# A graph-attention and mixture kernel: setup transfers spread over queues, moments two pairs ahead, first pair aggregated in fp32, maxima of pairs 1 and 2 later

### Which function is being tuned?

```python
# N = 6250 nodes, D = 256, 106250 edges sorted by dst, 4 heads of 64, 8 experts
def _L0_gnn_ref(feat, dist, W, w_att_src, w_att_dst, src, dst):   # feat = layernorm(x)
    ft = (feat @ W).reshape(n, H, OUT)
    e_src = jnp.sum(ft * w_att_src, axis=-1, keepdims=True)
    e_dst = jnp.sum(ft * w_att_dst, axis=-1, keepdims=True)
    e = e_src[src] + e_dst[dst]
    e = jnp.where(e >= 0, e, NEG_SLOPE * e)
    emax = jax.ops.segment_max(e, dst, num_segments=n)
    ex = jnp.exp(e - emax[dst])
    denom = jax.ops.segment_sum(ex, dst, num_segments=n)
    m = ft[src] * (ex / denom[dst] * dist)
    return jax.ops.segment_sum(m, dst, num_segments=n).reshape(n, H * OUT)

x = x + _L0_gnn_ref(_layernorm(x), ...)
x = x + _L0_ffn_ref(_layernorm(x), ...)   # softmax router; 8 experts, each two
                                          # batch-normed relu layers 256x256 and an output layer
```

### Which lines change?

- X comes in six groups of growing size instead of 25 pairs. The first two go on SyncE's queue. The other four, W, the attention vectors, the small parameters and then all expert weights go on ScalarE's queue, ahead of its first activation. SyncE's queue keeps the table stores; the first windows of edge indices go on GpSimd's queue.
- DVE computes the moments of a pair two pairs ahead of its normalisation, and PE's projections alternate between two pairs of PSUM banks. The index work and the batch-norm constants, which stood behind the pairs, are put between them.
- The first pair is aggregated by fp32 matmuls straight from the gathered rows, without the split in two parts. Its masks and maxima are done in a function of its own, `first`.
- The maxima of pairs 1 and 2, with all work of those pairs behind them, move 3 and 1 steps later; their two stages have 11 and 9 steps instead of 8. GpSimd's pacing of the gathers of pairs 1 and 2 has new lists.

```diff
+X_GROUPS = (0, 1, 2, 4, 8, 16, 25)
...
-def over_stages(pairs, body):
-
-    for n in range(-2, pairs):
-        f, g, a = (Pair(n + d) if 0 <= n + d < pairs else None for d in range(3))
-        body(f, g, a)
+def over_stages(pairs, first, body):
+
+    first(Pair(0))
+    for n in range(-1, pairs):
+        body(*(Pair(n + d) if 0 <= n + d < pairs else None for d in range(3)))
+
+
+def shift(g):
+
+    return {1: 3, 2: 1}.get(g.n, 0) if g is not None else 0
...
             load_x(sp, 0)
             load_x(sp, 1)
             sp.dma_start(dst_all[0:NT, :], dst.rearrange("(a b) -> a b", a=NT)).then_inc(p_all, 16)
...
-            over_pairs(4, NP, load_and_store)
...
+            over_pairs(0, LOW_AT, store_rows)
...
+            over_pairs(LOW_AT, NP, store_rows)
...
+            load_window(pool, Pair(0))
+            pool.wait_ge(low_stored, 32)
+            for u in range(2):
+                load_low(pool, Pair(0), u)
+            pool.wait_ge(t_stored[0], 16 * ((NP + 1) // 2))
+            pool.wait_ge(t_stored[1], 16 * (NP // 2))
...
+            second = [None, None] + released((
+                (carry_ready, 1, 1), (logit_ready, 1, 1), (ex_ready, 1, 3), (msg_ready, 1, 2), (msg_ready, 2, 2), (msg_ready, 3, 2),
+                (onehot_ready, 5, 2), (msg_ready, 4, 2), (var_ready, 1, 3), (onehot_ready, 7, 2), (var_ready, 2, 2), (xn_ready, 2, 1),
+                (xT_ready, 1, 3), (rexp_ready, 1, 2), (h1_kept, 2, 2), (h2_kept, 1, 2), (h1_kept, 3, 2)))
...
-                if not g.begins(1):
-                    pe.wait_ge(t_rows, g.n * 2)
+                if not g.begins(2):
+                    pe.wait_ge(t_rows, (g.n - 1) * 2)
...
-                        mm = pe.matmul(bankE[u][0:NT, 0:ROWX], xT[:, g.par, c, u, :], wx[:, c, :],
+                        mm = pe.matmul(t_bank[g.par][u][0:NT, 0:ROWX], xT[:, g.par, c, u, :], wx[:, c, :],
...
-                pe.wait_ge(lo_ready, g.n * CHUNKS + c + 1)
+                if g.begins(1):
+                    pe.wait_ge(msg_ready, c + 1)
+                    u, cols = c // 2, (c % 2) * TC
+                    for t in range(TC):
+                        mm = pe.matmul(bankE[u][0:NT, 0:ROW], onehot[:, c, t, :].bitcast(F32), gath[:, g.slot(u), cols + t, :],
+                                       start=(cols + t == 0), stop=(cols + t == TE - 1))
+                    mm.then_inc(agg_done, 1)
+                    return
...
-                for s in range(EX):
-                    if f is not None:
+                for s in range(EX + d):
+                    run = f is not None and s < EX
+                    if run:
                         layer1(f, s, nothing)
...
-                    if g is not None and 2 <= s < 2 + CHUNKS:
-                        aggregate(g, s - 2)
+                    if g is not None and 2 + d <= s < 2 + d + CHUNKS:
+                        aggregate(g, s - 2 - d)
...
+            load_x(act, 2)
+            load_x(act, 3)
...
+            load_x(act, 4)
+            load_x(act, 5)
+            for buf, dram in ((w1, W1), (w2, W2), (wo, Wo)):
+                act.dma_start(buf[:], dram.rearrange("e (c k) n -> k (e c) n", k=P)).then_inc(weights_in, 16)
...
-            act.wait_ge(win_in[1], PER_WIN)
-            for buf, dram in ((w1, W1), (w2, W2), (wo, Wo)):
-                act.dma_start(buf[:], dram.rearrange("e (c k) n -> k (e c) n", k=P)).then_inc(weights_in, 16)
...
             def normalise(g):
                 moments(g)
-                norm(g + -1)
+                norm(g + -2)
```

More of the change, by code:

```diff
@@ L32 @@
 RING = 2
+LOW_AT = 12
+NORMS = 4
 SLOTS = 4
@@ L69, in over_pairs, with late @@
         body(Pair(n))
-def over_stages(pairs, body):
-    for n in range(-2, pairs):
-        f, g, a = (Pair(n + d) if 0 <= n + d < pairs else None for d in range(3))
-        body(f, g, a)
+def over_stages(pairs, first, body):
[4 more added lines that the diff above has]
+    return {1: 3, 2: 1}.get(g.n, 0) if g is not None else 0
+def late(g):
+    return g is not None and shift(g) > 0
 def before(f, s, steps):
@@ L218, in gnn_ffn_kernel @@
             sem("wx_ready"), sem("bn_turned"), sem("bn_sum"), sem("bn_root"), sem("bn_ready"))
-        t_x = [sem("t_x0"), sem("t_x1")]
+        t_x = [sem(f"t_x{i}") for i in range(len(X_GROUPS) - 1)]
         t_var, t_std, t_norm, t_turned, t_xT, t_ft, t_rows = (
@@ L337, in gnn_ffn_kernel, with load_x, load_window @@
         PER_ROWS = 16 * TE
+        def load_x(eng, k):
+            lo, hi = X_GROUPS[k:k + 2]
+            if hi <= 2:
+                target = x_first[0:NT, lo, :, :]
+            else:
+                target = x_all[0:NT, (lo - 2) * 2 * D:(hi - 2) * 2 * D].rearrange("p (k d) -> p k d", d=D)
+            eng.dma_start(target, x.rearrange("(k p) d -> p k d", p=NT)[:, lo * 2:hi * 2, :]).then_inc(t_x[k], 16)
+        def load_window(eng, g):
+            for u in range(2):
+                first = eng.value_load(plan_i[0:1, bass.ds(g.tile(u), 1)], min_val=0, max_val=E)
+                for buf, dram, off in ((src_win, src_pad.bitcast(U32), 0), (dst_win, dst_pad, 1), (dist_win, dist_pad, 0)):
+                    eng.dma_start(buf[:, g.win, u, :], dram[bass.ds(first + off, WIN)].rearrange("(p t) -> p t", t=TE)
+                                  ).then_inc(win_first if g.begins(1) else win_in[g.win], 16)
@@ new lines, in window_here, with load_low @@
+        def window_here(eng, g):
+            if g.begins(1):
+                eng.wait_ge(win_first, PER_WIN)
+            else:
+                eng.wait_ge(win_in[g.win], (g.n // WINS + (g.win > 0)) * PER_WIN)
+        def load_low(eng, a, u):
+            first = eng.value_load(plan_i[0:1, bass.ds(a.tile(u), 1)], min_val=0, max_val=E)
+            eng.dma_start(onehot_t[:, u, :], dst_low[bass.ds(first, WIN)].rearrange("(a t) -> a t", a=1).broadcast_to([P, WIN])
+                          ).then_inc(low_first if a.begins(1) else dst_low_in[u], 16)
@@ L398, in path @@
                 sp.wait_ge(gp_plan, 1)
+                sp.nop().then_inc(setup_done, 1)
             general(sp, path)
[L401 to L407, removed]
             def load_res(g):
@@ L412, in load_dst_low @@
             def load_dst_low(a, u):
[L414 to L418, removed]
+                sp.wait_ge(edge_done, a.tile(u) - 1)
+                load_low(sp, a, u)
             def store(f):
@@ L444, in body @@
                     load_dst_low(a + 1, 1)
-            over_stages(NP, body)
+            over_stages(NP, first, body)
             store(Pair(NP - 1))
@@ L510, in path, with released @@
                     pool.nop().then_inc(tile_go, 1)
+                pool.wait_ge(setup_done, 1)
             general(pool, path)
-            pool.wait_ge(setup_done, 1)
+            load_window(pool, Pair(0))
+            pool.wait_ge(low_stored, 32)
+            for u in range(2):
+                load_low(pool, Pair(0), u)
+            pool.wait_ge(t_stored[0], 16 * ((NP + 1) // 2))
+            pool.wait_ge(t_stored[1], 16 * (NP // 2))
+            def released(events):
+                return [(sem, count) if r == 0 else None for sem, count, rows in events for r in range(rows)]
@@ L515, in pace @@
+            early = {0: {}, 1: dict(enumerate(second)), 2: dict(enumerate(third))}
+            assert len(second) == len(third) == 2 * TE
             def pace(g, row):
-                if g.begins(1):
+                if g.n in early:
+                    event = early[g.n].get(row)
+                    if event is not None:
+                        pool.wait_ge(*event)
                     return
[L519 to L545, removed]
@@ L546, in pace @@
-                if r or not rows:
+                f, step, kind, r = Pair(g.n - 3), FROM, 0, row
+                while r >= BEHIND[step % EX][kind]:
+                    r -= BEHIND[step % EX][kind]
+                    step, kind = (step, kind + 1) if kind < 3 else (step + 1, 0)
+                f, step = f + step // EX, step % EX
+                if r:
                     return
@@ L550, in pace @@
                     pool.wait_ge(h1_done, at + 1)
-                elif kind == 1 and at >= 1:
+                elif kind == 1:
                     pool.wait_ge(h2_done, at)
-                elif kind == 2 and at >= 2:
+                elif kind == 2:
                     pool.wait_ge(y_done, at - 1)
-                elif kind == 3:
+                elif not f.begins(1):
                     pool.wait_ge(agg_done, (f.n + 1) * CHUNKS + step - 1)
             def gather(g):
-                pool.wait_ge(win_in[g.win], (g.n // WINS + 1) * PER_WIN)
+                window_here(pool, g)
                 for u in range(2):
-                    if g.tile(u) >= SLOTS:
-                        pool.wait_ge(lo_ready, 2 * (g.tile(u) - SLOTS + 1))
+                    if g.n == 2:
+                        pool.wait_ge(agg_done, 2 * u + 2)
+                    elif g.n > 2:
+                        pool.wait_ge(lo_ready, 2 * (g.tile(u) - SLOTS - 1))
```

(194 more changed lines are left out.)

283 lines of the change are left out of this document (133 added, 150 removed).

### What does the profiler show before the change?

The page is one execution under the profiler, slowest core; times in us unless marked ns, Lnnn a source line. Parts: engine busy times, 40 slices in busy tenths (PEclk is TensorE's granted clock), DMA queues, the critical chain, the costliest instruction groups (busy, mean ns, idle before and its releaser), DMA issues.

```text
span 1706.2 us, 23915 instructions
## 1 busy us (share of the span) xinstructions
PE 1501.1 (88%) x8358; PEld 1294.4 (76%) x8358; DVE 1218.4 (71%) x2207; ACT 780.1 (46%) x1353; POOL 1034.6 (61%) x926
## 2 busy tenths in 40 slices
PE   2653036899999999999999999999999999999998
PEld 1442034788888888888888888888888888888887
DVE  3334156777787779777978787878787878797751
ACT  1331013455455455445555555545545554555553
POOL 1001766776777677667777776677777777777100
PEclk9887556999999999999999999999999999999999
DMA  3333933434434343434344434343444344433000
GB/s 121 104 106 96 287 93 102 122 106 113 120 105 122 111 119 108 121 109 125 103 123 115 122 100 126 107 127 103 126 113 125 102 125 114 122 103 107 25 1 13
DMA packets 106040, 187.48 MB, mean 110 GB/s; under 512 B 38454, under 2 KB 70475, under 8 KB 105890
## 3 DMA queue, kind: packets, MB, share of 16 engines
q0 software_dynamic: 43664, 121.77, 25.5%
q1 hardware_dynamic: 55264, 57.76, 11.1%
q10 hardware_dynamic: 6992, 6.42, 1.3%
HBM read 172.72 MB, written 14.42 MB: 110 GB/s over the span
## 4 chain that ended last, share of the span: by engine, by line
PE 65%; DVE 10%; issue 8%; DMA 6%; ACT 5%; another core or an unknown queue 5%; SPq 0%; POOL 0%; DVEq 0%; ACTq 0%
PE bankH L701 32%; PE bankY L730 15%; PE bankE L661 6%; PE bankE L660 6%; DMA gath<-in_x 5%; ACT h L894 2%; ACT msg_hi L866 2%; PE bankB L646 2%; PE bankE L596 1%; DVE x L1348 1%; DVE msg_lo L1279 1%; DVE onehot L1237 1%; DVE gath L1273 1%; DMA x_res<-in_x 1%
## 5 line engine op out<-in xcount | busy, mean ns | idle before, releaser
L565 POOL DMA_INDIRECT gath<-table,src_win x900 | 1027.2, 1141 | 533.2 <-issue 255.8
L894 ACT ACTIVATE h<-bankH,bn_shift,bn_scale 128x250 f32<-128x250 f32 x800 | 400.3, 554 | 443.8 <-PE bankH L701 314.7
L701 PE MATMUL bankH<-h,w 128*128 128x250 f32 x1600 | 450.2, 401 | 12.4 <-ACT h L894 11.9
L730 PE MATMUL bankY<-wo,h 128*125 128x256 f32 x1600 | 380.0, 380 | 8.1 <-DVE x L1348 8.1
L701 PE MATMUL bankH<-xT,w 128*128 128x250 f32 x1600 | 377.9, 379 | 0.9 <-ACT h L894 0.9
L1279 DVE TENSOR_TENSOR msg_lo<-gath,msg_hi 128x2340 fp32r<-128x2340 f32 x100 | 259.5, 2595 | 117.6 <-ACT msg_hi L866 77.3
L730 PEld LDWEIGHTS bankY<-wo,h 128*125 128x125 f32 x1600 | 297.0, 188 | 50.6 <-issue 9.2
L866 ACT ACTIVATE msg_hi<-gath 128x2340 fp32r<-128x2340 f32 x100 | 215.3, 2153 | 240.3 <-DVE gath L1273 123.4
L701 PEld LDWEIGHTS bankH<-xT,w 128*128 128x128 f32 x1600 | 296.1, 192 | 31.8 <-ACT h L894 0.9
L701 PEld LDWEIGHTS bankH<-h,w 128*128 128x128 f32 x1600 | 277.6, 199 | 37.2 <-issue 20.2
L660 PE MATMUL bankE<-msg_hi,onehot 128*125 128x260 f32 x900 | 245.2, 309 | 20.4 <-DVE msg_lo L1279 17.5
(11 more groups left out here) (164 smaller groups left out, 874.5 us busy)
## 6 DMA issues: line engine op xcount, KB each, us to landing
onehot_t<-dst_low SPq DMA_DIRECT2D x50, 576.0 KB
gath<-table,src_win POOLq DMA_INDIRECT x900
x_res<-in_x SPq DMA_DIRECT2D x27, 250.0 KB
table<-gath SPq DMA_DIRECT2D x25, 253.9 KB
out<-x SPq DMA_DIRECT2D x25, 250.0 KB
gath<-in_x SPq DMA_DIRECT2D x23, 250.0 KB
w<-in_L_ffn_W ACTq DMA_DIRECT2D x2, 2048.0 KB
wo<-in_L_ffn_Wo ACTq DMA_DIRECT2D x1, 2048.0 KB
```

The lines of the kernel that those rows point to most:

```text
L565: pool.indirect_dma_start(gath[:, g.slot(u), t, :], None, table, bass.IndirectOffsetOnAxis(src_win[:, g.win, u, t:t + 1], 0)).then_inc(row ...
L701: mm = pe.matmul(target[:, hc * 2 * NT:(hc + 1) * 2 * NT], weights[:, e * KC + c, hc * P:(hc + 1) * P], operand(c), start=(c == 0), stop=( ...
L730: mm = pe.matmul(bankY[0:NT, u * D:(u + 1) * D], h2[:, e % 2, c, u, :], wo[:, e * KC + c, :], start=(c == 0), stop=(c == KC - 1))
L894: ins = act.activation(target[:, e % 2, hc, :, :].rearrange("p u n -> p (u n)"), source[:, hc * 2 * NT:(hc + 1) * 2 * NT], ACT.Relu, bias= ...
```

### How fast was the old version?

| what | value |
|---|---|
| time, median of 3 runs | 1710.11 us (1708.05 to 1710.91) |
| the profiled execution's own time | 1707.86 us |
| its span in the profile | 1706.2 us |
| PE busy | 1501.1 us, 88% of the span |
| DVE / ACT / POOL busy | 71% / 46% / 61% |

### What was expected?

Steady PE-bound expert steps, 1431 us, were taken as unchanged. Gains of 31 (setup), 11 (gathers) and 20 us (first pair) sum to 62; about 10, 4 and 3 given back leave net 45: 1664 us, range 1640 to 1692.

### Faster or slower?

Slower: a run takes 1.4% more time than it did.

The changed kernel takes 1736.26 us (median of 10 runs, 1728.17 to 1744.11) against 1710.82 us for the kernel before in the same comparison: a ratio of 1.0139 with a 95% interval of 1.0107 to 1.0171. The ratio is that of the means. The kernel is slower, outside the predicted range and on the far side. The profiled execution took 1727.23 us, less than each of the ten; its span is 1725.6 us. What follows goes by the two profiled spans, which differ by 19.4 us, where the medians differ by 25.4.

A forecast was written before the change was run, and what follows sets the result against it.

The forecast's parts named there:

- the time at which ScalarE becomes free: Setup: ScalarE issues some 12 MB before its first root; first activation near 40 us, last store near 120 instead of 151.
- 42 us earlier: Start of the gathers: 31 us gained by the setup's earlier end, 11 us more because gathers then start at once.
- The setup's own rate: Setup: grouped x loads remove the 9.42 us wait for one pair, leaving about 3 us a pair; 25 pairs.
- The first pair: First pair's aggregation: no split; 36 fp32 matmuls in 18 to 33 us instead of about 45, some 20 us less.
- What the longer stages give back: Stages 0 and 1: 3 and 1 steps without expert work cost about 10 and 4 us; pair 3's late gather 3.
- The rival named: Stores wait, ScalarE held past 50 us, setup ends near 150, steps cost 29, gathers 15: about 1720; slower 0.05, same 0.03.

### Why was the prediction wrong?

**The main cause is the hold of ScalarE at the start.** The step that failed is the time at which ScalarE becomes free. The prediction saw that ScalarE must issue some 12 MB of transfers before its first activation and put that activation near 40 us; it came at 83.19 us, with PE and DVE idle from 40 to 80 us. The setup's normalisation waits for ScalarE's square roots, so the gathers started at 173.66 us, 10.9 us later than before, where 42 us earlier was forecast. The kernel was forecast 45 us shorter, and its profiled span was 19.4 us longer; of the 64 us between, the 43 us from 40 to 83.19 us are the largest part. Two runs that shorten the hold by different means show what it costs. With the weights issued after the setup ScalarE was free at 48.9 us, the gathers started 24.3 us earlier, and the ratio to the kernel before fell from 1.0139 to 1.0007. With the x loads cut into 112 and 13 partitions it was free at 51.4 us, the gathers started 30.6 us earlier, and the ratio fell to 0.9951. No run freed ScalarE at 40 us, so what the last 9 to 11 us of the hold cost is not shown.

**Behind it stands the transfer rate, which the forecast did not work out.** 12 MB in 40 us is 300 GB/s, less what the queue still holds when its last transfer is accepted (wo, 2 MB, was accepted at 83.1 us and landed 18.6 us after its issue at 77.16 us); in the changed kernel only the weights moved so fast, 300 GB/s between 70 and 90 us with a DMA share of 1.11. X came at 102 to 118 GB/s with a share of 0.31 to 0.34; split at partition 112, the same x loads had a share of 0.88 and moved at 210 GB/s before any weights were issued. The page before already told it: in the setup its DMA digit is 3 and it moves some 105 GB/s. How many engines a transfer used is not shown: the 5 of the expectation above is 0.31 times 16, and the share is a mean over all 16.

**The setup's own rate was nearly right.** 3 us a pair was forecast. From the first normalisation at 85 us to the last store's landing at 173.4 us the 25 pairs took 3.5 us each, held by table stores of 4.3 to 8.9 us with two buffers (79.0% of the chain that ended last from 106 to 174 us); before, from the first x at 15.8 us to 150.9 us, 5.4 us each. The faster rate was real, but it began 43 us later than assumed. The stores too are 125 partitions wide, and between 100 and 120 us, with only them and small transfers under way, the DMA share is 0.30; no run cut them.

**The first pair was right in its sum, but not by the split alone.** From the first gather to the first expert matmul 92 us were forecast, because the fp32 aggregation needs no split in two parts, and 87.8 us measured (112.1 before). The 72 matmul records of the aggregation ran in 18.6 us, where 18 to 33 us were forecast. But the change also paces the gathers of pairs 1 and 2 anew, which the forecast left out. With the same fp32 aggregation and those gathers unpaced, first gather to first router matmul took 123.3 us, longer than the 115.6 us before, instead of the 91.2 us of the change. So the saving needs the pacing, and that the forecast met it is in part luck.

**What the longer stages give back was mis-sized: 17 us forecast, 39.9 us measured** over stages 0 to 2, each from one router matmul to the next (74.3, 88.0 and 58.7 us against 68.1, 56.0 and 57.0). The forecast counted steps without expert work. That moving the maxima of pairs 1 and 2 later, by 3 and 1 steps, costs much of it is shown. With pair 2's maxima back at their usual step, stage 1 fell from 88.0 to 64.2 us while stage 0 grew by 8.8 us, and the time fell by 0.7%. With both pairs' maxima back, and pair 1's gather unpaced, stages 0 to 2 took 23.1 us less than in the change, stage 1 only 56.4 us; but first gather to first router matmul took 35 us more, and the ratio was 1.0221. What the later maxima of pair 1 are worth by themselves stays open.

What the forecast lacked besides is the gathers' side. These two timelines, GpSimd's and then ScalarE's, are from the end of stage 0 and the start of stage 1 of the changed kernel:

```profile
297.11 0.94 POOL L585 DMA_INDIRECT gath<-table,src_win  x1 [1.57 <-DVE gath L1349]
...
336.31 0.95 POOL L585 DMA_INDIRECT gath<-table,src_win  x1 [0.30 <-issue]
...
353.04 0.95 POOL L585 DMA_INDIRECT gath<-table,src_win  x1 [0.30 <-issue]
357.68 0.94 POOL L585 DMA_INDIRECT gath<-table,src_win  x1 [3.70 <-remote]
```
```profile
347.47 0.21 ACT L947 ACTIVATE rexp<-rsub 125x16 f32<-125x16 f32 x1 [5.68 <-issue]
357.51 1.01 ACT L957 ACTIVATE h<-bankH,bn_shift,bn_scale 128x250 f32<-128x250 f32 x2 [9.83 <-remote]
```

From 297.11 to 353.04 us 40 rows go out with no wait between them: the rest of pair 2's, and from 336.31 us the first 14 of pair 3's, whose pacing events (steps of the first pair's experts) have passed already in the longer stage 0. ScalarE then waits until 357.51 us for expert matmuls that the profile has ended by 344.3 us, and DVE's next accumulation starts at 357.54 us, 11.6 us behind its matmul; the last of the 40 gathers ended at 353.99 us, and both resume 3.5 us later. That taking the pacing away costs time was shown apart: with pairs 1 and 2 unpaced the kernel took 3.65% longer than before instead of 1.39%. That the burst is what holds this stage is read from the trace and not shown; no run paced pair 3's gather anew.

**The rival named was the right one in kind.** The prediction's strongest way to the other side, ScalarE held past 50 us and added steps that cost in full, gave about 1720 us; it was given too small a chance (0.03 for the same time, 0.05 for slower). Even it had the setup end near 150 us, where the last store landed at 173.4 us.

### What carries over to other kernels?

Bulk transfers put on a compute engine's queue can hold that engine, here until 83.19 us: sum the bytes ahead of its first instruction and divide by the rate that the profile shows for that shape of transfer, not for the best one (here 118 GB/s, not 300). Here a DMA share near 0.31 while x was all that loaded, against 1.11 with the weights alone, marked the slow shape, and cutting the partitions differently was worth at least as much as moving the weights (1.9% against 1.3%). Where a gather is paced by events of other engines, a change of their order must be checked for events that have already passed.

### What did the runs show of the hardware that was not expected?

- The same x bytes on the same queue moved at 102 GB/s as 125 partitions (20 to 40 us), and as 112 and 13 at 210 GB/s (20 to 30 us, before the weights were issued).
- A transfer of 8 KB held ScalarE for 23.42 us, behind the x groups queued ahead of it; with the split x loads the same transfer held it for 1.22 us, after the x groups themselves had held it for 10.78 us.
- Beside a long unbroken row of gathers, one about every 1.25 us, engines that share no data with them ran slowly: PE started one matmul in 2.1 to 2.8 us, and in another stretch engines resumed up to 13 us after the matmuls that they waited for had ended by the profile. Beside a row of 14 in the change PE was not slow (18 matmuls in 6.35 us, then 54 in 12.23 us). In the kernel before, beside a row of 5 (226.09 to 231.11 us) that followed one of 10, PE started six matmuls of 0.38 to 0.55 us 1.5 to 2.1 us apart (225.11 to 234.69 us). From what length of row on it comes, and by which path, is not shown.
